# Key and query rows held twice in fp32, two transposes per chunk instead of three, high and low parts split after the transpose

### What does this kernel compute?

```python
xn = layernorm(x)                                   # x: (2, 4096, 512), fp32
h = (xn - mean(xn)) * rsqrt(var(xn) + 1e-5) * gamma + beta
keys, queries = h @ Wk.T + bk, h @ Wq.T + bq        # (2, 4096, 64) each
values = h @ Wv.T + bv                              # (2, 4096, 512)

def step(W, qkv):                                   # W: (2, 512, 64), starts at 0
    y_t = W @ q_t
    err = W @ k_t - v_t
    return W - 0.01 * err[:, :, None] * k_t[:, None, :], y_t
s = xn + scan(step)

xr = mu_r * xn + (1 - mu_r) * xn_prev               # xn_prev: one token back
xk = mu_k * xn + (1 - mu_k) * xn_prev
f = sigmoid(xr @ W_r) * (square(relu(xk @ W_k)) @ W_v)
out = x + s * silu(f)
```

### What was edited?

`kq32` now holds, per chunk, the keys twice and then the queries twice, in fp32: a first VectorE pass writes each once and a copy doubles them. TensorE transposes the two 128 by 128 fp32 blocks of each chunk into `a_ps`, so that after it the 128 partitions hold the same 64 channels twice. ScalarE copies all four blocks to `kqT` in one activation and the key blocks once more into slot 2 in a second. VectorE then subtracts, on 64 of the 128 partitions, so that one half of the partitions holds high parts and the other low parts (`kqT_low`, placed behind `v_rows(t, 0)`), and `products` waits for that. `kn` keeps high and low key rows for the state update, now without the third copy of the high part, and `qn` is gone. The transposes wait for the doubled rows and for ScalarE's last `turned` copy, and `tk` waits for the low key rows.

```diff
--- before.py
+++ after.py
@@ -131,18 +131,18 @@
         xrT = halves("xrT", [P, CC, TT])
 
 
-        kq32 = sb("kq32", [P, J, KQ])
-        kn = [sb(f"kn{i}", [P, J, 5 * DS], F32R) for i in range(2)]
-        qn = sb("qn", [P, J, 2 * DS], F32R)
+        kq32 = sb("kq32", [P, J, 2, 2 * DS])
+        kn = [sb(f"kn{i}", [P, J, 4 * DS], F32R) for i in range(2)]
 
         kqT = sb("kqT", [P, J, 4, C], F32R)
-        KQT_OUT = (slice(0, 3), slice(1, 4))
+        KQT_OUT = (slice(0, 2), slice(1, 4, 2))
+        KQT_K = (1, 0)
         KQT_Q = (0, 3)
         KQT_KQ = (slice(0, 2), slice(1, 4, 2))
         IS_K = (1, 0)
         v32 = sb("v32", [P, D])
         v = [halves(f"v{i}", [P, J, D]) for i in range(2)]
-        at32 = kq32
+        at32 = kq32[:, :, 0]
         at = [halves(f"at{i}", [P, J, C]) for i in range(2)]
         z = sb("z", [P, LEVELS + 1, C])
         beta_b = z[:, 0:CC]
@@ -227,8 +227,8 @@
         kq_ev = sem("kq_ev")
         kn_hi = sem("kn_hi")
         kn_lo = sem("kn_lo")
-        qn_hi = sem("qn_hi")
-        qn_lo = sem("qn_lo")
+        kqT_lo = sem("kqT_lo")
+        kq_twice = sem("kq_twice")
         kqT_mm = sem("kqT_mm")
         kqT_ev = sem("kqT_ev")
         g_mm = sem("g_mm")
@@ -283,7 +283,7 @@
 
 
         HC = CC // 2
-        WEIGHTS = [(wkq, (kq32, ypick)), (wv, (stage[:, 0], stage[:, 1])), (wfk, (g[:, 0], g[:, 1])),
+        WEIGHTS = [(wkq, (kq32[:, :, 0], ypick)), (wv, (stage[:, 0], stage[:, 1])), (wfk, (g[:, 0], g[:, 1])),
                    (wr, (gate_r, o)), (wfv, (x_res[:, 0], x_res[:, 1]))]
         NW = len(WEIGHTS)
         SCALED = 2
@@ -566,10 +566,11 @@
                     act.wait_ge(kq_back, t.nth(1, 0))
                 copy(kqT32, bank(t, "kq")[:, 0:TT]).then_inc(kq_copied, 1)
 
-            def kqT_copy(t, j):
-                act.wait_ge(kqT_mm, t.nth(J, j + 1))
-                src = (b_ps, a_ps)[j]
-                copy(kqT[:, j, KQT_OUT[t.par]], src[:, 0:3 * C].rearrange("p (k q) -> p k q", k=3)).then_inc(kqT_ev, 1)
+            def kqT_copy(t):
+                act.wait_ge(kqT_mm, t.nth(1, 1))
+                both = a_ps.rearrange("p (j k q) -> p j k q", j=J, k=2)
+                copy(kqT[:, :, KQT_OUT[t.par]], both)
+                copy(kqT[:, :, 2], both[:, :, KQT_K[t.par]]).then_inc(kqT_ev, 1)
 
             def v_high(t, j):
                 act.wait_ge(v_ev, t.nth(J, j + 1))
@@ -641,8 +642,7 @@
                 if prev:
                     t_high(p)
                 if main:
-                    kqT_copy(t, 0)
-                    kqT_copy(t, 1)
+                    kqT_copy(t)
                     v_high(t, 0)
                 if first:
                     gate_part(t)
@@ -849,23 +849,28 @@
                     dve.wait_ge(at_lo, t.nth(1, 0))
                 f = bank(t, "kq")
                 for j in range(J):
-                    last = V.scalar_tensor_tensor(kq32[:, j], f[:, TT + j * C:TT + (j + 1) * C], st_keep[t.par][:, 2, j:j + 1],
-                                                  bias_kq, ALU.mult, ALU.add)
+                    last = V.scalar_tensor_tensor(kq32[:, j, :, 0:DS],
+                                                  f[:, TT + j * C:TT + (j + 1) * C].rearrange("p (k e) -> p k e", k=2),
+                                                  st_keep[t.par][:, 2, j:j + 1],
+                                                  bias_kq.rearrange("p (k e) -> p k e", k=2), ALU.mult, ALU.add)
                 last.then_inc(kq_ev, 1)
                 dve.wait_ge(kq_ev, t.nth(1, 1))
-                rows = kn[t.par].rearrange("p j (b e) -> p j b e", e=DS)
-                for j in range(J):
-                    k32 = kq32[:, j, 0:DS].unsqueeze(1).to_broadcast([P, 2, DS])
-                    last = rounded(rows[:, j, 0:2], k32)
-                rounded(rows[:, :, 4], kq32[:, :, 0:DS]).then_inc(kn_hi, 1)
-                rounded(qn[:, :, 0:DS], kq32[:, :, DS:KQ]).then_inc(qn_hi, 1)
+                V.tensor_copy(kq32[:, :, :, DS:2 * DS], kq32[:, :, :, 0:DS]).then_inc(kq_twice, 1)
+                dve.wait_ge(kq_twice, t.nth(1, 1))
+                rounded(kn[t.par][:, :, 0:2 * DS], kq32[:, :, 0]).then_inc(kn_hi, 1)
                 dve.wait_ge(kn_hi, t.nth(1, 1))
-                for j in range(J):
-                    k32 = kq32[:, j, 0:DS].unsqueeze(1).to_broadcast([P, 2, DS])
-                    last = rest(rows[:, j, 2:4], k32, rows[:, j, 0:2])
-                last.then_inc(kn_lo, 1)
-                dve.wait_ge(qn_hi, t.nth(1, 1))
-                rest(qn[:, :, DS:KQ], kq32[:, :, DS:KQ], qn[:, :, 0:DS]).then_inc(qn_lo, 1)
+                rest(kn[t.par][:, :, 2 * DS:4 * DS], kq32[:, :, 0], kn[t.par][:, :, 0:2 * DS]).then_inc(kn_lo, 1)
+
+            def kqT_low(t):
+
+                dve.wait_ge(kqT_ev, t.nth(1, 1))
+                k = KQT_K[t.par]
+                both = a_ps.rearrange("p (j k q) -> p j k q", j=J, k=2)
+                low, high = slice(DS, 2 * DS), slice(0, DS)
+                V.tensor_tensor(kqT[low, :, KQT_OUT[t.par]], both[low], kqT[low, :, KQT_OUT[t.par]].bitcast(F32),
+                                ALU.subtract)
+                V.tensor_tensor(kqT[high, :, 2], both[high, :, k], kqT[high, :, 2].bitcast(F32),
+                                ALU.subtract).then_inc(kqT_lo, 1)
 
             def v_rows(t, j):
                 dve.wait_ge(v_mm, t.nth(J, j + 1))
@@ -965,6 +970,7 @@
                     t_low(p)
                 if main and not begun:
                     v_rows(t, 0)
+                    kqT_low(t)
                 if nxt:
                     carry_over(n)
                 if prev:
@@ -1047,6 +1053,7 @@
             dve.wait_ge(pick_sum, 1)
             V.tensor_tensor(pick[:, :, 1], lastT.unsqueeze(1).to_broadcast([P, LEVELS + 1, C]), pick[:, :, 0],
                             ALU.subtract).then_inc(pick_sum, 1)
+            kqT_low(first)
             masked(first)
             dve.wait_ge(bias_mm, 2)
             V.tensor_tensor(bias_v, u_ps, bias_v, ALU.add).then_inc(bias_add, 1)
@@ -1192,24 +1199,20 @@
                 if h:
                     last.then_inc(kv_mm, 1)
 
-            def kq_transposes(t, j):
-
-                if j == 0:
-                    pe.wait_ge(kn_lo, t.nth(1, 1))
-                    pe.wait_ge(qn_lo, t.nth(1, 1))
-                    if not (isinstance(t.pair, int) and t.off < 1):
-                        pe.wait_ge(t_lo, t.nth(1, 0))
-                dst = (b_ps, a_ps)[j]
-                rows = kn[t.par][:, j].bitcast(F32)
-                sources = [rows[:, DS:3 * DS], rows[:, 3 * DS:5 * DS]]
-                sources.insert((0, 2)[t.par], qn[:, j].bitcast(F32))
-                for k, source in enumerate(sources):
-                    last = nc.tensor.transpose(dst[:, k * C:(k + 1) * C], source, ident)
+            def kq_transposes(t):
+
+                pe.wait_ge(kq_twice, t.nth(1, 1))
+                if not (isinstance(t.pair, int) and t.off < 1):
+                    pe.wait_ge(turned, t.nth(LEVELS, 0))
+                for j in range(J):
+                    for i in range(2):
+                        k = i if KQT_K[t.par] == 0 else 1 - i
+                        last = nc.tensor.transpose(a_ps[:, (2 * j + i) * C:(2 * j + i + 1) * C], kq32[:, j, k], ident)
                 last.then_inc(kqT_mm, 1)
 
             def products(t):
 
-                pe.wait_ge(kqT_ev, t.nth(J, 2))
+                pe.wait_ge(kqT_lo, t.nth(1, 1))
                 for j in range(J):
                     both = kqT[:, j, KQT_KQ[t.par]]
                     dst = a_ps[:, 2 * j * C:2 * (j + 1) * C].rearrange("p (k q) -> p k q", k=2)
@@ -1249,8 +1252,7 @@
             def tk(p):
 
                 pe.wait_ge(t_lo, p.nth(1, 1))
-                if p.off < NT - 1:
-                    pe.wait_ge(kqT_ev, (p + 1).nth(J, 1))
+                pe.wait_ge(kn_lo, p.nth(1, 1))
                 for j in range(J):
                     rows = kn[p.par][:, j]
                     last = split_mm(b_ps[:, j * C:(j + 1) * C], (rows[:, 0:2 * DS], rows[:, 2 * DS:4 * DS]),
@@ -1296,8 +1298,7 @@
                 if main:
                     v_half(t, 0, 1)
                     v_half(t, 1, 0)
-                    kq_transposes(t, 0)
-                    kq_transposes(t, 1)
+                    kq_transposes(t)
                     v_half(t, 1, 1)
                 if prev:
                     tk(p)
```

### Where does the old version spend its time?

One profiled execution on the slowest core, in us unless ns is written; L12 is line 12 of the kernel. 1 busy time (PEld: TensorE's weight loads), 2 busy tenths in 40 slices (PEclk: granted clock), 3 DMA queues, 4 the chain that ended last, 5 costly groups with the idle time before them and its releaser, 6 DMA issues.

```text
span 1225.5 us, 21441 instructions
## 1 busy us (share of the span) xinstructions
PE 1191.1 (97%) x6994; PEld 1039.4 (85%) x6994; DVE 932.4 (76%) x1858; ACT 686.0 (56%) x1436; POOL 585.4 (48%) x630
## 2 busy tenths in 40 slices
PE   6699999999999999999999999999999999999995
PEld 4688888888888888888888888888888888888884
DVE  7578787778787778877778877778878778877752
ACT  4555566555566555566555566554566555556541
POOL 2644455444454545455545454535454535445531
PEclk9799999999999999999999999999999999999997
DMA  5111101111101111101111101111101111111000
GB/s 191 35 44 44 50 21 52 43 51 43 51 17 51 43 51 43 51 17 51 43 51 43 51 17 51 43 51 43 51 25 44 43 51 50 45 39 47 17 27 26
DMA packets 29796, 55.39 MB, mean 45 GB/s; under 512 B 2384, under 2 KB 3024, under 8 KB 29776
## 3 DMA queue, kind: packets, MB, share of 16 engines
q1 hardware_dynamic: 28800, 54.53, 12.2%
q10 hardware_dynamic: 976, 0.60, 0.2%
HBM read 38.35 MB, written 16.78 MB: 45 GB/s over the span
## 4 chain that ended last, share of the span: by engine, by line
PE 95%; DVE 3%; ACT 1%; issue 1%; POOL 0%; POOLq 0%; DVEq 0%; ACTq 0%
PE f_ps L1073 62%; PE u_ps L1073 12%; PE a_ps L1073 5%; PE s_ps L1279 4%; PE x_ps L1240 3%; PE f_ps L1105 2%; PE a_ps L1235 2%; PE b_ps L1073 2%; PE b_ps L1207 1%; PE a_ps L1207 1%; PE b_ps L1247 1%; PE x_ps L1223 1%; PE f_ps L1125 1%; DVE act L818 0%; DVE xn L793 0%
## 5 line engine op out<-in xcount | busy, mean ns | idle before, releaser
L907 DVE TENSOR_TENSOR ypick<-x_ps,pick 128x256 f32<-128x256 f32 x192 | 80.5, 419 | 167.6 <-PE x_ps L1240 167.5
L398 POOL TENSOR_TENSOR v_lo<-v,v_hi 128x512 fp32r<-128x512 f32 x64 | 96.6, 1509 | 205.8 <-ACT v_hi L491 205.8
L818 DVE SCALAR_TENSOR_TENSOR mix<-xt,rest_mu,mix 128x256 f32<-128x256 f32 x128 | 170.8, 1375 | 0.0
L412 POOL TENSOR_TENSOR actT_lo<-act,actT_hi 128x512 fp32r<-128x512 f32 x64 | 91.1, 1423 | 156.0 <-ACT actT_hi L621 149.4
L1073 PE MATMUL f_ps<-xkT_hi,wfk_lo 128*128 128x256 f32 x512 | 152.9, 299 | 6.7 <-DVE v L874 5.1
L1073 PE MATMUL f_ps<-xkT_lo,wfk_hi 128*128 128x256 f32 x512 | 145.8, 285 | 0.0
L1073 PE MATMUL f_ps<-xkT_hi,wfk_hi 128*128 128x256 f32 x512 | 145.7, 284 | 0.0
L491 ACT ACTIVATE turn<-a_ps 128x256 f32<-128x256 f32 x192 | 73.1, 381 | 96.2 <-PE a_ps L1235 96.2
L418 POOL TENSOR_TENSOR o<-o,g 128x512 f32<-128x512 f32 x64 | 88.1, 1376 | 81.3 <-DVE o L953 81.3
L1073 PE MATMUL f_ps<-wr_hi,xrT_lo 128*128 128x512 f32 x256 | 111.4, 435 | 0.0
L491 ACT ACTIVATE u_hi<-u_ps 128x512 fp32r<-128x512 f32 x64 | 38.3, 599 | 127.5 <-PE u_ps L1073 127.5
(11 more groups left out here) (188 smaller groups left out, 3534.3 us busy)
## 6 DMA issues: line engine op xcount, KB each, us to landing
x_in<-x SPq DMA_DIRECT2D x32, 512.0 KB, 3.3
x_res<-x SPq DMA_DIRECT2D x32, 512.0 KB, 4.1
out<-o SPq DMA_DIRECT2D x64, 256.0 KB, 2.0
stage<-Wv_t SPq DMA_DIRECT2D x2, 512.0 KB, 7.0
g<-Wfk_t SPq DMA_DIRECT2D x2, 512.0 KB, 10.4
x_res<-Wfv_t SPq DMA_DIRECT2D x2, 512.0 KB, 13.5
gate_r<-Wr_t SPq DMA_DIRECT2D x1, 512.0 KB, 11.4
o<-Wr_t SPq DMA_DIRECT2D x1, 512.0 KB, 12.2
```

The costliest lines, as they stand in the source:

```text
L398: nc.gpsimd.tensor_tensor(v[t.par][1][:, j], v32, v[t.par][0][:, j].bitcast(F32), ALU.subtract).then_inc(v_lo, 1)
L412: nc.gpsimd.tensor_tensor(actT[1][:, half], act32[:, half], actT[0][:, half].bitcast(F32), ALU.subtract).then_inc(act_lo, 1)
L818: last = V.scalar_tensor_tensor(own[:, c], xt[:, c, 0:TT], rest_mu[:, mu, c:c + 1], own[:, c], ALU.mult, ALU.add)
L907: V.tensor_tensor(ypick, x_ps[:, 0:C].unsqueeze(1).to_broadcast([P, 2, C]), pick[:, i - 1], ALU.mult).then_inc(picked, 1)
```

### How fast was the old version?

| what | value |
|---|---|
| median of 3 runs | 1227.04 us (1225.67 to 1228.09) |
| profiled execution | 1227.22 us, span 1225.5 us |
| TensorE matmul (PE) busy | 1191.1 us, 97% |
| VectorE (DVE) busy | 932.4 us, 76% |
| ScalarE (ACT) busy | 686.0 us, 56% |
| GpSimd (POOL) busy | 585.4 us, 48% |
| share of the ending chain on PE | 95% (DVE 3%, ACT 1%) |

### What did the forecast say?

TensorE was taken to bound the stretch; a loss of 0.4 to 0.5 us a tile, less 0.22 us for dropped transposes, was put at net 3 to 8 us in all, giving 1231.0 us, range 1219.5 to 1241.0.

### Did it help?

| | before | after |
|---|---|---|
| median | 1227.10 us (1224.69 to 1228.09, 6 runs) | 1266.67 us (1266.23 to 1268.24, 6 runs) |
| profiled span | 1225.5 us | 1265.1 us |
| TensorE (PE) busy | 1191.1 us | 1206.5 us |
| VectorE (DVE) busy | 932.4 us | 979.2 us |

The account below looks back on a forecast made before the run.

Parts of the forecast that it names:

- dropping two transposes a tile: TensorE's row transposes: two of six go at 0.11 us each, 0.22 us a tile, 7.0 us over 32 tiles.
- ScalarE's copies would end 1.34 us after the transposes' start: ScalarE behind the transposes: copies of 512 columns (0.60 us) and 256 (0.3 to 0.4), overlapping by 0.1, end about 624.2.
- the products' operand come about 0.1 us later than before: Key/query products on TensorE: they could run 0.22 us earlier but find their operand about 0.1 us later than now.
- 1.05 forecast: VectorE's two subtractions on 64 partitions, 512 and 256 columns: 1.05 us for both, ending at 625.25.
- VectorE, being in order, would wait for the copies: VectorE idles for kqT, so the carry copy moves from 622.83 to 625.2.
- the 1.5 us of carry, residual and normalisation: VectorE behind the subtractions: carry copy, residual and normalisation take 1.5 us, to 626.7.
- the 0.75 forecast: VectorE's kp low part begins 0.75 us later than its 625.96, putting the first coupling factors at 628.57.
- forecast loss of 0.1 to 0.25 us a tile: Whole steady tile: net loss after the dropped transposes' 0.22 us, 3 to 8 us in all.
- a loss of 0.4 to 0.5 us: TensorE's step on the coupling factors: loss per tile against the ideal, before 0.22 us is got back.
- the weight load put at some 0.3 us ahead of 628.62: TensorE's step on the coupling factors: its weight load some 0.3 us before 628.62, due 0.22 us earlier still.
- The strongest way to the other side: Copies and subtractions some 0.4 us shorter: neither products nor coupling factors late, full 7.0 us gained, 1220.0 us.

Follow-up runs that it names:

- both moved: The changed kernel with the first tile's two subtractions ahead of VectorE's low key parts and all other tiles' behind the normalisation: 1231.69 us, ratio to before 1.0045.

### Why the direction was right and the size ten times too small

The main cause of the 39.6 us is where the two new VectorE subtractions, which make the low parts of the transposed keys and queries, stand in VectorE's fixed order. VectorE waits there 1.46 us a tile with the carry copy, the residual and the normalisation behind it, and what these delay is what TensorE waits for: the low part of `kp` (an operand of the `u_ps` products) and the coupling factors `z` (an operand of the first block product). The carry copy also falls into a GpSimd operation and takes 0.82 us instead of 0.15. With the subtractions behind the normalisation, and the first tile's earlier too, the kernel took 1231.69 us instead of 1266.67; the later order is worth 28.7 us of that.

The sum, by runs:

| part | us | from |
|---|---|---|
| two transposes a tile fewer | -6.8 | subtractions and their wait left out: 1220.29 against 1227.10 |
| the subtractions and their wait at all, in the better order (0.32 us a tile, and about 2 at the start) | +11.4 | both moved: 1231.69 against 1220.29 |
| the subtractions ahead of carry, residual, normalisation | +28.7 | first tile earlier alone against both moved: 1260.37 - 1231.69 |
| the first tile's subtractions late in VectorE's start-up | +6.3 | 1266.67 - 1260.37 |
| together | +39.6 | |

The 0.32 us a tile are the periods of the kernel with both moved and of the one without subtractions, 36.69 and 36.37 us. Each term is good to about 1 us, the first and the last to about 2: the kernel before took 1227.65 to 1227.75 us beside the experiments, where the table has 1227.10, and in the profiles of the changed kernel and its variants, alike up to there, the first tile's transposes begin anywhere from 20.16 to 21.98 us.

Point by point:

- That dropping two transposes a tile is worth 0.22 us each tile, 7.0 us in all, held: with the subtractions and their wait left out the kernel took 1220.29 us, and a tile 36.37 us instead of 36.58.
- That ScalarE's copies would end 1.34 us after the transposes' start and the products' operand come about 0.1 us later than before was right: the copies took 0.88 us together and ended 1.35 us after it, and the load for the products came 2.56 us after the transposes' start instead of 2.42. The subtractions took 1.13 us together, against 1.05 forecast. They did not overlap: the second started 0.71 us after the first, which took 0.69, while the operation behind the low part of `u`, just as long (0.68), started 0.60 us after it (653.30 to 653.90). The Trainium skill, "VectorE: DVE Perf Modes", section "Two Vector instructions with no wait between them", says that a VectorE instruction is held until all earlier ones have finished when an operand of it starts in another group of 32 partitions than in the last instruction that read, or wrote, the same memory. The trace agrees: the first of the two works on partitions 64 to 127, the second on 0 to 63.
- That VectorE, being in order, would wait for the copies and so delay the carry copy, the normalisation and the kp low part was the right mechanism. Its size failed. The forecast took the 1.5 us of carry, residual and normalisation over from the kernel before, as if they would take the same 1.4 us later. They took 2.2 (647.57 to 649.78), because the carry copy now falls into GpSimd's low value part (647.08 to 648.36) and took 0.82 us instead of 0.15. So the kp low part came 1.54 us late relative to the transposes instead of the 0.75 forecast (645.14 to 649.78 is 4.64 us; before, 622.86 to 625.96 is 3.10), and both TensorE steps behind it waited (0.60 us ahead of the `u_ps` products, 0.45 us ahead of the first block product). Those 0.79 us on top of the forecast loss of 0.1 to 0.25 us a tile give 0.9 to 1.04, and 1.04 was measured. Of the 0.79, 0.7 is this one term, 1.5 us where 2.2 were measured: it is the step of the steady tile that failed. With GpSimd's operation held back until the normalisation was done, the copy took 0.15 us and the kernel 1250.71 us: 16.0 of the 39.6 us came back. The Trainium skill, "SBUF — State Buffer", section "Who interferes with whom", says that a VectorE `copy`, `cast` or `tensor_scalar` can, under conditions on its operands, use the port pair that it shares with GpSimd, and that whichever of the two issued first has the pair for its whole instruction. The trace agrees: GpSimd began 0.49 us ahead of the copy, and the copy ended 0.03 us behind it.
- Such a collision already stood in the trace of the kernel before, at another place: VectorE's copy of the same four columns back out of `carry` took 0.67 us there on average (32 times), and ended 0.03 us behind a GpSimd operation that had begun before it (VectorE, then GpSimd):

```profile
632.39 0.71 DVE L808 COPY xt<-carry 128x4 f32<-128x4 f32 x1
```

```profile
631.87 1.20 POOL L403 TENSOR_TENSOR at_lo<-kq,at_hi 128x256 fp32r<-128x256 f32 x1
```

- The net loss of a tile was forecast at 0.1 to 0.25 us and measured at 1.04 (37.62 against 36.58), 31 us over 30 periods. Two small slips made the forecast smaller still, by under 0.1 us each: a loss of 0.4 to 0.5 us less 0.22 is 0.18 to 0.28 and not 0.1 to 0.25, and the weight load put at some 0.3 us ahead of 628.62 began at 628.23, 0.39 ahead.
- The start of the kernel was not in the forecast at all, which multiplied a steady tile by 32. In the first tile the subtractions were put just ahead of the masks, a place that VectorE reaches only at 28.83 us, long after ScalarE's copies were done (about 23.8). TensorE idled 6.47 us. Behind the idle stretch the granted clock was 0.69 of 2.4 GHz, against 1.00 before, and the eight bias matmuls took 5.28 us instead of 3.60. Moving this one call forward so that the products began at 24.46 us gave 6.3 us back; from the first tile's transposes to the second's it was 4.3 us in the profiles (59.12 to 54.81). What the clock has in this is open: the bias matmuls took 5.29 us behind an idle stretch of 2.28 us in that kernel, and 3.60 us at a granted clock of 1.00 behind one of 2.27 us when all other tiles' subtractions stood later too.
- The strongest way to the other side, 1220.0 us if the copies and subtractions were 0.4 us shorter, named the right ceiling (1220.29 with no subtractions and no wait), but the copies and subtractions were not shorter.

One thing more was learned by a run whose outcome was not expected. With VectorE's wait kept and the subtractions left out, the kernel took 1239.61 us, 19.3 over the one without the wait: the carry copy then passed ahead of GpSimd's operation, but the two normalisation operations took 1.97 us instead of 0.99. So the collision follows whichever of these operations is pushed into GpSimd's stretch; it isn't a property of the carry copy. How the 28.7 us of the order divide between plain delay and collision is known by an estimate only: holding GpSimd back returned 0.51 us a tile, but its operation then met a later VectorE operation on the same path, which took 0.44 us instead of 0.28. Together that is the copy's 0.67 us a tile, some 21 us over 31 tiles.

### What carries over to other kernels?

Work that waits for another engine delays all that stands behind it in its engine's order, so a wait is priced by what stands behind it and not by its own result; put it behind the work that is ready. When operations are moved in time, lay the other engines' timeline beside their new place before taking their old durations over. Trace a new dependency once through the first tile too: a call that costs little in the loop can stand behind several microseconds of start-up work.

### What did the runs show of the hardware?

- A VectorE copy of 128 by 4 elements took 0.15 us alone and 0.82 us when it began during a GpSimd subtraction with two inputs in SBUF (31 times in the changed kernel, mean 813 ns; mean 168 ns with GpSimd held back). The two normalisation operations of 128 by 512, with scalars read per partition, went from 0.99 to 1.97 us in the same company.
- A subtraction on 64 partitions by 512 columns out of PSUM took 0.695 us, as long as one on all 128 partitions (0.687): half the partitions saved nothing.
